# Wider identity sums, quarters in the pair's inner layer, and four moves between engines, in a four-layer graph kernel

**Profiler page.** The page is one execution under the profiler, slowest core; times in us unless marked ns, Lnnn a source line. Parts: engine busy times, 40 slices in busy tenths (PEclk is TensorE's granted clock), DMA queues, the critical chain, the costliest instruction groups (busy, mean ns, idle before and its releaser), DMA issues.

```text
span 165.9 us, 2337 instructions; the slowest of 8 cores (163.4 to 165.9 us)
## 1 busy us (share of the span) xinstructions
PE 147.4 (89%) x807; PEld 108.8 (66%) x807; DVE 104.6 (63%) x274; ACT 79.5 (48%) x181; POOL 35.2 (21%) x51
## 2 busy tenths in 40 slices
PE   6997999999999799796999869999999999979930
PEld 5665856997775467574733227698688889858820
DVE  0079886899978646828856608547537887372283
ACT  3117685678734156348668543242657880022100
POOL 0042000025555500000176760300003550000000
PEclk9999969999999999999999999999999999999995
DMA  6999950000000181000000000000000000000001
GB/s 104 225 296 376 343 201 4 0 4 0 2 0 10 11 325 47 2 0 0 0 4 0 0 0 0 0 4 0 0 4 4 0 0 0 4 2 0 4 0 63
DMA packets 2881, 8.46 MB, mean 51 GB/s; under 512 B 352, under 2 KB 736, under 8 KB 2864
## 3 DMA queue, kind: packets, MB, share of 16 engines
q1 hardware_dynamic: 2576, 7.81, 14.9%
q10 hardware_dynamic: 288, 0.43, 1.3%
HBM read 7.97 MB, written 0.26 MB: 50 GB/s over the span
## 4 chain that ended last, share of the span: by engine, by line
PE 67%; DVE 15%; ACT 5%; DMA 5%; issue 3%; POOL 2%; SPq 1%; DVEq 1%; POOLq 0%; ACTq 0%
PE PS L412 11%; PE PS L791 6%; DMA HNAT<-in_h_nat 5%; PE PS L836 4%; PE PS L527 4%; PE PS L543 4%; PE PS L714 4%; PE PS L466 4%; PE PS L592 3%; PE PS L703 3%; PE PS L607 3%; PE PS L795 2%; PE PS L704 2%; PE PS L798 2%; PE PS L524 2%
## 5 line engine op out<-in xcount | busy, mean ns | idle before, releaser
L466 PE MATMUL PS<-ADJH,ONR 128*128 128x512 f32 x60 | 19.3, 433 | 0.2
L1035 ACT ACTIVATE arena<-PS,WT 128x64 f32<-128x64 f32 x56 | 12.3, 331 | 5.1 <-PE PS L798 5.1
L1071 POOL TENSOR_TENSOR arena<-arena,CC 128x512 f32<-128x512 f32 x8 | 8.3, 1041 | 26.1 <-DVE arena L1233 26.1
L466 PEld LDWEIGHTS PS<-ADJH,ONR 128*128 128x128 f32 x60 | 10.5, 189 | 4.3 <-issue 1.7
L1361 DVE TENSOR_REDUCE NMX<-PS 128x1 f32<-128x1024 f32 x8 | 9.7, 1224 | 5.5 <-PE PS L704 5.5
L992 ACT ACTIVATE arena<-PS,NMX 128x1024 f32<-128x1024 f32 x8 | 8.9, 1116 | 6.2 <-DVE NMX L1361 6.2
L714 PE MATMUL PS<-arena,AVN 128*64 128x512 f32 x32 | 8.6, 617 | 1.8 <-POOL AVN L1109 1.5
L527 PE MATMUL PS<-TG,OH 128*128 128x128 f32 x72 | 10.1, 262 | 0.0
L527 PEld LDWEIGHTS PS<-TG,OH 128*128 128x128 f32 x72 | 9.6, 190 | 0.0
L543 PE MATMUL PS<-XWHL,ADJH 128*128 128x130 f32 x63 | 8.3, 277 | 0.9 <-ACT ADJH L871 0.7
L470 PE MATMUL PS<-TSB 128*128 128x512 f32 x23 | 7.9, 494 | 1.3 <-DVE TSB L1130 1.3
(11 more groups left out here) (267 smaller groups left out, 338.0 us busy)
## 6 DMA issues: line engine op xcount, KB each, us to landing
RAW<-in_adj_tr SPq DMA_DIRECT2D x8, 512.0 KB, 12.2
arena<-in_l_weights SPq DMA_DIRECT2D x1, 1536.0 KB, 9.1
arena<-in_h_tr SPq DMA_DIRECT2D x2, 256.0 KB, 7.8
WT<-in_weights SPq DMA_DIRECT2D x1, 386.0 KB, 9.3
CN<-in_consts ACTq DMA_DIRECT2D x1, 257.0 KB, 5.9
arena<-in_x_tr SPq DMA_DIRECT2D x1, 256.0 KB, 5.3
HNAT<-in_h_nat SPq DMA_DIRECT2D x1, 256.0 KB, 8.1
XN<-in_x_nat SPq DMA_DIRECT2D x1, 256.0 KB, 17.2
```

The lines of the kernel that those rows point to most:

```text
L466: pe.matmul(PS[:, bank, :], ONR[:, :], ADJH[:, 0, 0:HALF], start=True, stop=True)
L1035: ins = act.activation(PR[t][:, HALF + d * F:HALF + (d + 1) * F], PS[:, YPAIR[t % len(YPAIR)][1], d * F:(d + 1) * F], ACT.Copy, scale=wt(W ...
```

**Starting point.**

- median of 3 runs: 167.99 us (167.35 to 168.37)
- the profiled execution: 167.79 us, span of its slowest core 165.9 us
- busy share of the span: PE 89%, DVE 63%, ACT 48%, POOL 21%
- chain that ended last: PE 67%, DVE 15%, ACT 5%, DMA 5%, issue 3%
- granted clock, 40 slices, in tenths: 9999969999999999999999999999999999999995
- L412 PE, 128x512, x32 (adjacency spreads): 7.8 us busy, 396 ns mean

**Computes.**

```python
def layernorm(x): return (x - mean(x)) / sqrt(var(x) + 1e-5)      # over 64 features

def L0(x, H, adj):                          # hypergraph attention, 64 edges
    h = x @ W
    s = leaky_relu(h @ a_node, 0.2)
    alpha = softmax(where(H.T > 0, s, NEG), -1)
    agg = alpha @ h
    beta = sigmoid((h @ a_gn)[:, None] + (agg @ a_ge)[None, :])
    all_he = elu(beta[..., None] * h[:, None] + (1 - beta[..., None]) * agg[None])
    scores = lambda f: tanh(f @ fcW + fcb) @ av
    coefs1 = softmax(where(H > 0, scores(elu(agg)), NEG), -1)
    g = einsum('ne,nef->nf', coefs1, all_he)
    industry = (adj / max(adj.sum(-1), 1)) @ (x @ W_ind)
    pair = stack([industry, g])
    return sum(softmax(scores(pair)) * pair)
def L1(x, adj):                             # attention, then the adjacency
    Q, K, V = x @ Wq + bq, x @ Wk + bk, x @ Wv
    return relu((softmax(Q @ K.T, 0) @ adj) @ V)
def L2(x, A):                               # Chebyshev, K=3, D=16 embeddings
    As = [eye, A, 2 * A @ A - eye]
    w, b = einsum('nd,dkio->nkio', emb, weight), emb @ bias
    return einsum('nki,nkio->no', [a @ x for a in As], w) + b
def L3(x, A):
    for i in range(2): x = relu((A @ x) @ net_params[i])
    return x

x = layernorm(x + L0(x, H, adj));  x = layernorm(x + L1(x, adj))
x = layernorm(x + L2(x, adj));     x = layernorm(x + L3(x, adj))   # x: (8, 1024, 64)
```

**Modification.** Six edits. (1) The identity sums of tiles 5 and 7 take 128 columns at a time, and VectorE adds the two halves as it reads the bank. (2) The pair's inner layer runs in quarters of 256 nodes, and the score products stand without `keep_clock` between them. (3) The gather of slot 0 comes behind the slot rows, and GpSimd takes over two VectorE operations (`HNAT`, `LASTL`). (4) K's first half, Q, and K's second half are formed in this order, K in banks 2 and 7. (5) VectorE forms the last tile's values `AVN`, which GpSimd formed. (6) In the last layer norm ScalarE centres the second half.

```diff
@@ (1) TensorE, folded_here; VectorE
-                    pe.matmul(PS[:, bank, 0:F], ident, X3[:, t, :], start=True, stop=False)
-                    for d in range(D):
-                        ins = pe.matmul(PS[:, bank, 0:F], ident, PR[t][:, d * F:(d + 1) * F], start=False, stop=(d == D - 1))
-                    ins.then_inc(y_folded, 1)
+                    for d in range(D // 2):
+                        pe.matmul(PS[:, bank, 0:P], ident, PR[t][:, d * P:(d + 1) * P], start=(d == 0), stop=False, skip_group_check=True)
+                    pe.matmul(PS[:, bank, 0:F], ident, X3[:, t, :], start=False, stop=True, skip_group_check=True).then_inc(y_folded, 1)
...
-                link(dve, dve.tensor_copy(X3[:, 5, :], PS[:, 5, 0:F]))
+                link(dve, dve.tensor_reduce(X3[:, 5, :], PS[:, 5, 0:P].rearrange("p (a f) -> p f a", f=F), AX.X, ALU.add))
...
-                link(dve, dve.tensor_copy(X3[:, 7, :], PS[:, 6, 0:F]))
+                link(dve, dve.tensor_reduce(X3[:, 7, :], PS[:, 6, 0:P].rearrange("p (a f) -> p f a", f=F), AX.X, ALU.add))
@@ (2) TensorE; ScalarE; VectorE
+        HID = ((2, 3), (4, 5), (6, 7), (0, 1))
+        QTR = HALF // 2
...
-                for h in range(2):
-                    pe.wait_ge(turned_D if h else turned_A, T_G + 1)
+                for q in range(4):
+                    pe.wait_ge(turned_D if q // 2 else turned_A, T_G + 1)
                     for n in range(2):
                         r = slice(F * n, F * n + F)
-                        ins = pe.matmul(PS[:, 2 + 2 * h + n, :], WT[r, W_FC:W_FC + P], IGT[r, half(h)], start=True, stop=True)
+                        ins = pe.matmul(PS[:, HID[q][n], 0:QTR], WT[r, W_FC:W_FC + P], IGT[r, q * QTR:(q + 1) * QTR], start=True, stop=True)
                     ins.then_inc(hid_ready, 1)
-                keep_clock(4, 6)
-                for h in range(2):
-                    pe.wait_ge(td_ready, h + 1)
-                    for t in tiles(h):
-                        ins = pe.matmul(PS[:, 7, t:t + 1], TN[h][:, tile(t % HT)], wt(W_AV, 1), start=True, stop=True)
-                        if t == NT - 1:
-                            ins.then_inc(sc2_ready, 1)
-                        elif t < NT - 2:
-                            keep_clock(1, 6)
+                pe.wait_ge(tn_done, 1)
+                keep_clock(4, 3)
+                for q in range(4):
+                    pe.wait_ge(td_ready, q + 1)
+                    for t in (2 * q, 2 * q + 1):
+                        ins = pe.matmul(PS[:, 2, t:t + 1], TN[q][:, tile(t % 2)], wt(W_AV, 1), start=True, stop=True)
+                ins.then_inc(sc2_ready, 1)
...
-                keep_clock(4, 4)
+                keep_clock(7, 4)
...
-                for h in range(2):
-                    act.wait_ge(hid_ready, h + 1)
-                    act.activation(TN[h], PS[:, 2 + 2 * h:4 + 2 * h, :].rearrange("p a c -> p (a c)"), ACT.Tanh, bias=wt(W_FCB, 1)).then_inc(tn_done, 1)
+                for q in range(4):
+                    act.wait_ge(hid_ready, q + 1)
+                    act.activation(TN[q].rearrange("p (n c) -> p n c", n=2), PS[:, HID[q][0]:HID[q][0] + 2, 0:QTR], ACT.Tanh, bias=wt(W_FCB, 1)).then_inc(tn_done, 1)
...
-                for h in range(2):
-                    dve.wait_ge(tn_done, h + 1)
-                    dve.tensor_tensor(TN[h][:, 0:HALF], TN[h][:, 0:HALF], TN[h][:, HALF:N], ALU.subtract).then_inc(td_ready, 1)
+                for q in range(4):
+                    dve.wait_ge(tn_done, q + 1)
+                    dve.tensor_tensor(TN[q][:, 0:QTR], TN[q][:, 0:QTR], TN[q][:, QTR:HALF], ALU.subtract).then_inc(td_ready, 1)
@@ (3) TensorE; GpSimd (the same two operations leave VectorE)
                 for j in range(SLOTS):
-                    if j == 5:
-                        gather(0)
                     pe.wait_ge(oh_ready, j + 1)
...
+                gather(0)
                 gather(1)
-                industry([5, 6])
+                industry([5])
...
-                between = {0: lambda: industry([7]), 5: flags, 6: industry_low}
+                between = {0: lambda: industry([6]), 1: lambda: industry([7]), 5: flags, 6: industry_low}
...
+                pool.tensor_scalar(HNAT[:, :, :], HNAT[:, :, :], 0.0, None, ALU.is_gt).then_inc(deg_ready, 1)
+                pool.wait_ge(adj_high, NT)
+                pool.wait_ge(rest_seen, 1)
+                pool.tensor_tensor(LASTL[:, :], RAW[:, NT - 1, :], bits(ADJH[:, NT - 1, :]), ALU.subtract).then_inc(adj_low, 1)
@@ (4) TensorE (ScalarE and VectorE read the banks in the same order)
+        K_BANK = (2, 7)
...
-                for n, (at, ready) in enumerate(((2, k_ready), (4, q_ready))):
-                    for h in range(2):
-                        pe.matmul(PS[:, at + h, :], KQH[:, tile(n)], X1T[:, half(h)], start=True, stop=False)
-                        pe.matmul(PS[:, at + h, :], KQL[:, tile(n)], X1T[:, half(h)], start=False, stop=True).then_inc(ready, 1)
+                for n, h, bank, ready in ((0, 0, K_BANK[0], k_ready), (1, 0, 4, q_ready), (1, 1, 5, q_ready), (0, 1, K_BANK[1], k_ready)):
+                    pe.matmul(PS[:, bank, :], KQH[:, tile(n)], X1T[:, half(h)], start=True, stop=False)
+                    pe.matmul(PS[:, bank, :], KQL[:, tile(n)], X1T[:, half(h)], start=False, stop=True).then_inc(ready, 1)
...
-                        pe.wait_ge(k_out, 2)
+                        pe.wait_ge(k_out, 1)
...
+                pe.wait_ge(k_out, 2)
                 for t in range(NT):
                     ins = pe.matmul(PS[:, 7, t * F:(t + 1) * F], AVF[:, tile(t)], wt(W_V, F), start=True, stop=True)
@@ (5) VectorE, behind the loop over tiles; GpSimd does so only for i < NT - 1
+                i = NT - 1
+                dve.wait_ge(rz_ready, NT)
+                dve.wait_ge(avn_ready, i)
+                dve.wait_ge(pv_done, i - RING + 1)
+                dve.tensor_tensor(AVN[:, i % RING, :], AV[:, i, :], RZ[:, i:i + 1].broadcast_to([P, F]), ALU.mult).then_inc(avn_ready, 1)
@@ (6) ScalarE, behind the deviation of the last norm; VectorE
+                act.activation(LN_C[:, :], LN_M[:, :], ACT.Copy, scale=-0.5).then_inc(ln_centring, 1)
+                act.wait_ge(ln_centring, 1)
+                for t in tiles(1):
+                    ins = act.activation(X3[:, t, :], X3[:, t, :], ACT.Identity, bias=LN_C[:, t:t + 1])
+                ins.then_inc(ln_centring, 1)
...
-                norm_factor(dve, X3, L_3, slice(0, HT), slice(HT, NT))
+                norm_factor(dve, X3, L_3, slice(0, HT))
                 for h in range(2):
+                    if h:
+                        dve.wait_ge(ln_centring, 2)
                     scaled(dve, X3, slice(h * HT, (h + 1) * HT))
```

More of the change, by code:

```diff
@@ L157, in program @@
         IGT = page(7)
-        TN = [page(9), page(10)]
+        TN = [half_page(9 + q // 2, q % 2) for q in range(4)]
+        HID = ((2, 3), (4, 5), (6, 7), (0, 1))
+        QTR = HALF // 2
         MZ = [half_page(11, i) for i in range(2)]
@@ L268, in program @@
         LN_T = sb("LN_T", [P, 1])
-        ln_var, ln_dev = sem("ln_var"), sem("ln_dev")
+        LN_C = sb("LN_C", [P, NT])
+        ln_var, ln_dev, ln_centring = (sem(x) for x in ("ln_var", "ln_dev", "ln_centring"))
         dstep = sem("dstep")
@@ L309, in centred, with norm_factor @@
             mark(dve.scalar_tensor_tensor(x[:, ts, :], over_features(LN_M[:, ts]), -0.5, x[:, ts, :], ALU.mult, ALU.add))
-        def norm_factor(dve, x, nth, first, later=None):
+        def norm_factor(dve, x, nth, first):
             norm_scales(dve)
@@ L318, in norm_factor @@
             centred(dve, x, first)
-            if later is not None:
-                centred(dve, x, later)
             dve.wait_ge(dstep, dn[0])
@@ L554, in industry_low @@
                 def industry_low():
-                    pe.wait_ge(adj_low, 2)
+                    pe.wait_ge(adj_low, 1)
                     pe.wait_ge(many_ready, 1)
@@ L954, in _ @@
                 act.activation(IGT[:, half(0)], PS[:, 0, :], ACT.Copy).then_inc(turned_A, 1)
-                for h in range(2):
-                    act.wait_ge(hid_ready, h + 1)
-                    act.activation(TN[h], PS[:, 2 + 2 * h:4 + 2 * h, :].rearrange("p a c -> p (a c)"), ACT.Tanh, bias=wt(W_FCB, 1)).then_inc(tn_done, 1)
+                for q in range(4):
+                    act.wait_ge(hid_ready, q + 1)
+                    act.activation(TN[q].rearrange("p (n c) -> p n c", n=2), PS[:, HID[q][0]:HID[q][0] + 2, 0:QTR], ACT.Tanh, bias=wt(W_FCB, 1)).then_inc(tn_done, 1)
                 act.wait_ge(sc2_ready, 1)
-                act.activation(KAP[:, :], PS[:, 7, 0:NT], ACT.Tanh, scale=0.5).then_inc(kap_tanh, 1)
+                act.activation(KAP[:, :], PS[:, 2, 0:NT], ACT.Tanh, scale=0.5).then_inc(kap_tanh, 1)
                 load_sqrt(act)
@@ L974, in _, with k_high_part @@
                 act.activation(BO[:, 0:HT, :], nodes(PS[:, 6, :])[:, 0:HT, :], ACT.Copy).then_inc(bo_out, 1)
```

(18 more changed lines are left out.)

**Estimate beforehand.** The prediction took one engine-hopping chain as the bound, TensorE holding 67% of its waits. Its terms summed to 6.7 us, 168.0 - 6.7 = 161.3; it predicted 161.5 us, range 159.8 to 164.0.

**Effect.** Change in run time: -3.1%.

The changed kernel takes 162.92 us (median of 4 runs, 161.65 to 163.47) beside 167.91 us before: a ratio of 0.969, with a 95% interval of 0.963 to 0.976. The time lies in the forecast's range, 1.4 us above the forecast of 161.5.

What follows compares the result with a forecast made beforehand.

Steps and rivals of the forecast that it cites:

- the identity sums: Folds of tiles 5 and 7: 18 passes instead of 34 halve each fold; 3.2 us, all on the path.
- the transposes of before: Pair's inner layer: eight 128-column passes in 1.09 us, about the 64-column time each, so passes look bound by weight load.
- the slot rows keep TensorE's work and only reorder it: 0.2: Slot rows, with slot 0's gather moved behind them: same TensorE work in another order, 0.2 us won.
- The inner layer in quarters: Pair's inner layer: quarters overlap tanh, subtraction and score products, six fillers go; 1.7 us counted.
- The wait for the second-layer weights: Behind the pair's inner layer: with TensorE ending near 61.5 us, this wait may return 0.3 us.
- K and Q: Scores no longer wait for the second half of K, half of 1.43 us: 0.7 us.
- The last centring: Last layer norm, at the end: one 0.43 us centring leaves VectorE, 0.3 us.
- The last values: Last tile's values: they skip a 1.27 us GpSimd operation standing ahead of them, 0.6 us.
- The feared fall of the clock in the spreads: Thinned fillers drop TensorE's clock; one pair of spreads doubles, 7.8 us more, giving 169.1 us; no chance of its own.

**Why the prediction was right in direction and 1.4 us too low.**

The main cause of the gain is the identity sums. Before, TensorE added 16 products of 64 columns for each of two tiles, 34 passes of 0.11 us to a tile, while VectorE waited. Sums of 128 columns take 18 passes of the same 0.11 us, so the products of a fold fall from 3.74 to 2.0 us. With this edit alone the kernel went from 168.26 to 164.86 us (3.1 us less by the ratio of 0.982), and the stretch it acts on, from the third layer's last product to the first matmul behind the next norm, from 11.3 to 7.8 us on every core. The forecast read this from the transposes of before, whose 128-column passes were no longer than the 64-column ones. Its divisions were loose: the 3.74 us hold 32 passes and not 34, and eight transposes in 1.09 us would be 0.14 each, as that time includes the end of the last. From start to start the trace has 0.11 us for both, so the reading holds. It said 3.2; the stretch gave 3.5, with 5.0 measured for the whole change. The 0.3 on top matches VectorE's wait of 0.28 us for the first fold, which also went.

The step that failed is "the slot rows keep TensorE's work and only reorder it: 0.2" won. Undoing that edit alone made the kernel 1.3 us faster (161.64 us, not 162.98, both timed side by side, as means of the executions that the ratios to before count). The work of TensorE is indeed the same, but the step did not follow the two operations that the edit moved to GpSimd (HNAT, which turns the node-edge matrix into ones and zeros, and LASTL, the remaining part of the last adjacency tile), nor VectorE's queue. On a core at full clock three things show.

- GpSimd's HNAT, moved to 16.2 us, holds VectorE's next small operation for 0.4 us (0.60, not 0.19), and that operation stands ahead of all slot rows. With both operations back on VectorE it took 0.19 again. Averaged over the cores, the first slot row begins at 22.30 to 22.85 us in the four kept traces with HNAT on GpSimd and at 22.06 to 22.45 us in the four without, which fits but would not show it alone.
- The slot rows end 1.3 us sooner behind the first of them, but VectorE gains nothing. The edit also put its copy of the slot rows ahead of the check of the nodes' degrees. So the check, once done while the slot rows ran, now comes between them and the slots' coefficients: VectorE idles 1.07 us for the rows before it, and one of the check's operations is held 0.9 us by GpSimd's LASTL. With the check left out, slot 0 started 1.1 us sooner and the stretch from the first slot row to the last sum fell from 32.5 to 31.7 us.
- The last adjacency tile's matmuls were moved behind the first accumulation, where the chain of waits runs through TensorE alone (32.7 to 49.1 us). With the last two tiles' matmuls put back, they fell into its earlier waits, and the stretch fell from 32.5 to about 31.8 us.

The latter two overlap: each alone recovers nearly all of the 0.8 us that the edit cost between the first slot row and the last sum. Neither was shown to shorten the kernel's time by itself.

The Trainium skill (SBUF — State Buffer, "SBUF: two separate sides") says that VectorE and GpSimd share one pair of ports as an exclusive lock, held for a whole instruction, against VectorE operations of certain kinds. The trace agrees in part: the held operations end within 0.1 us of GpSimd's, yet a 0.69 us selection within HNAT's recorded span was not held, nor an operation of 0.20 us there with the held one's kind and size. The lock itself was not isolated by a run: with the operations back on VectorE both the holding and the GpSimd work are gone.

The other terms, on a core at full clock:

- The inner layer in quarters: 1.7 with the wait was forecast, 1.31 came. The small result came 1.61 us sooner, and TensorE, not ScalarE, set its end: behind the filler it does 16 score passes in 1.84 us. The wait for the second-layer weights then returned 0.30, the size that was forecast for it (0 to 0.4 by core). That the weights came too late shows in the trace of the changed kernel, core 7 (timeline, 53 to 69 us), where ScalarE idles 1.57 us for them:

```profile
64.75 1.06 ACT L962 ACTIVATE WH<-arena 128x1024 fp32r<-128x1024 f32 x1 [1.57 <-DMA arena<-in_l_weights]
```

- K and Q: the scores wait for half of K alone; 0.7 forecast, 0.68 measured. The last centring, half of it given to ScalarE: 0.3 forecast, 0.34 to the last scaling, of which core 7's store gave back 0.25.
- The last values: 0.6 forecast, 0.24 measured. The operation was moved to VectorE to pass a GpSimd operation of 1.27 us. It began before that one ended, but took 0.46 us and still ended with it, as the timeline of the changed kernel's slowest core shows (92.5 to 99 us): 95.19 + 1.26 = 96.45, and 96.08 + 0.46 = 96.54. On VectorE it was sized as free of GpSimd, which it was not.

```profile
95.19 1.26 POOL L1111 TENSOR_TENSOR WL<-arena,WH 64x512 fp32r<-64x512 f32 x1
...
96.08 0.46 DVE L1383 TENSOR_TENSOR AVN<-AV,RZ 128x64 f32<-128x64 f32 x1
```

On core 7 the slot rows missed their forecast by 1.7 us and the inner layer and the last values by 0.4 each, the identity sums gave 0.3 more, and the store took 0.25 longer; that the time still fell within the range owes something to its width of over 4 us.

The feared fall of the clock in the spreads, with 7.8 us for a pair of them, did not come in the two profiled runs of the changed kernel: ahead of the last slice its page has the clock below 0.9 only from 20 to 28 us, in the slot rows, where the kernel before has it too. It is not ruled out. Three of the changed kernel's ten timed executions took 166.53 to 167.87 us, each with one core at a mean granted clock of 0.945 to 0.952, and no trace shows in which stretch; the kernel before had longer ones too (173.42 and 179.99 us). And with the slot edit undone, one core's spreads behind the first layer norm began 1.5 us later than the others' (7.50 us behind the small result, not 6.0; ScalarE waited for the second-layer weights), and its granted clock was then half from 69.8 to 73.2 us: from the first spread to the first scores it took 9.08 us and not 7.6, a price of 1.5 us and not 7.8.

**What to carry to other kernels.**

Before thin matmuls against one fixed operand are counted by their columns, look at what a wider one of the same kernel costs: where both passes take the same time, the wider is free, and here that was 3.5 us of the stretch it acts on, with 5.0 us for all six edits. Moving an operation to an idle engine is not free when that engine holds another: look for small operations on the other engine that would fall within the moved one's span. And when work is shifted into or out of a wait, follow the second engine's queue to the next thing that it releases; the slot rows took 1.3 us less and nothing behind them began sooner.

**What the runs showed that was not expected.**

In the profiled run of the kernel before, and in that of the changed one shown above, three of the eight cores had TensorE at its lower clock, 1.2 and not 2.4 GHz, in the slot rows. Two cores of the changed kernel, windows of 2 us with TensorE's busy time first and its granted clock ahead of the last two columns; the slowest core (core 2):

```profile
20.00:22.00 2.00, 1.81 (x13) 1.54 (x14) 0.81 (x3) 1.75 (x5) 0.00 (x0) 0.95 0.93 310
...
24.00:26.00 2.00, 2.00 (x6) 0.78 (x5) 2.00 (x4) 2.00 (x3) 0.00 (x0) 0.50 0.05 17
26.00:28.00 2.00, 2.00 (x6) 0.81 (x5) 0.03 (x1) 0.91 (x2) 0.94 (x1) 0.50 0.00 0
```

and core 7:

```profile
20.00:22.00 2.00, 1.81 (x14) 1.53 (x14) 0.81 (x3) 1.76 (x5) 0.00 (x0) 1.00 1.00 310
...
24.00:26.00 2.00, 2.00 (x11) 0.86 (x9) 2.00 (x4) 2.00 (x3) 0.00 (x0) 1.00 0.04 17
```

In the 2 us up to 22 the two were as busy, 1.81 us each, and yet only one fell. On core 2 the 18 slot rows took 6.67 us, on core 7 4.34. As the time is that of the slowest core, a stretch that only some cores pay for decides it: with the degree check left out the median core took 158.7 us, 0.7 less than the changed kernel's 159.4 (means of the executions that the ratios count), and the kernel no less (164.08 us). Which core falls, and why, stays open.
